# Attention's projections as half pieces in their own bank, three stack buffers, and the last shared groups moved behind the routed phases

### What is the reference?

```python
# attention
qkv = encodings @ attn_W + attn_b
scores = einsum('bhki,bhqi->bhkq', k, q) / sqrt(HS)
scores = where(mask, scores, -10000.0)
prob = softmax(scores, axis=2)                      # over the keys
out = combined.transpose(0, 2, 1, 3).reshape(b, n, d) @ out_W + out_b
x = layernorm(x + out)
# experts
topk_p, topk_i = top_k(softmax(router(x)), 2)
for _ in range(2):
    ctx = concat([integrated, v])                   # v = 0 in the first round
    x_sh, v_sh = inl(gelu(ctx @ shared_w1 + b) @ shared_w2 + b, integrated, v, mu)
    x_r, v_r = inl(experts(ctx, topk_i), integrated, v, mu), weighted and summed over the two
    integrated += halt * (sw * x_sh + (1 - sw) * x_r - integrated)
    v += halt * (sw * v_sh + (1 - sw) * v_r - v)
refined = gelu(integrated @ refine_w1 + b) @ refine_w2 + b
x = layernorm(x + (x + integration_weight * refined))

def inl(ctrl, xs, vs, mu):
    a, b, g = split(ctrl, 3)
    v_next = sigmoid(a) * vs - softplus(b) * (xs - mu)
    return xs + DT * sigmoid(g) * v_next, v_next
```

### Which lines change?

In attention the piece bank (bank 6) is taken from the maxima, which keep two banks. Every projection, turning and output projection of sequences in the middle goes through it in two halves, each at its own wave; queries, keys and values of a sequence are made two sequences ahead, the turned tokens three ahead. There are three query and key stacks, three value and residual buffers, and a stack is loaded whole. The value product of each group of four heads is split into its first key block and the rest, one wave apart. In the experts' part a list of units sets the order: five shared groups, the quads, three shared groups in the first round, and six, the quads, two in the second. The gathers wait for the last quad and no longer for the round's last unit, combines run beside the late shared groups, and the rings for the second round's gathers hold 5 quads (7 before) and 18 tiles (24 before).

```diff
...
+STACKS = 3
...
-        MAIN, MAXIMA, MAX_BANKS, OUTPUTS = 2, 4, 3, 7
+        MAIN, MAXIMA, MAX_BANKS, PIECE, OUTPUTS = 2, 4, 2, 6, 7
...
+        q_stack = [sb(f"q_stack{p}", [P, PAIRS, TOK], F16) for p in range(STACKS)]
+        k_stack = [sb(f"k_stack{p}", [P, PAIRS, TOK], F16) for p in range(STACKS)]
+        values = [sb(f"values{p}", [P, NT, HEADS, VW], F32) for p in range(3)]
...
-        LEAD = 4
-
-        AT_TURN2, AT_OUT3, AT_V, AT_TURN3, AT_X, AT_Q, AT_OUT0, AT_A = 1, 2, 3, 4, 5, 7, 8, 8
-        AT_K, AT_TURN0, AT_O, AT_OUT1, AT_TURN1, AT_MAX, AT_OUT2 = 10, 11, 11, 13, 15, 16, 18
+        LEAD = 5
+        AT_Q, AT_K, AT_V, AT_A, AT_O, AT_M, AT_X = (0, 1), (4, 6), (9, 11), (7, 8), (14, 16), 15, (17, 19)
+        AT_OUT3, AT_OUT0, AT_OUT1, AT_OUT2 = 2, 7, 12, 17
+        AT_TURN2, AT_TURN3, AT_TURN0, AT_TURN1 = 0, 5, 10, 15
+        AT_RSTD, AT_NORM = 19, 1
...
+        PIECES = [(2, "x0"), (2, "x1")]
+        for b in range(SEQS):
+            for k in range(KEYS):
+                for name, at, s in (("q", AT_Q, b + 2), ("k", AT_K, b + 2), ("a", AT_A, b - 1), ("v", AT_V, b + 2),
+                                    ("o", AT_O, b - 1), ("x", AT_X, b + 3)):
+                    if k in at and (ahead(s) if name in "qkvx" else s >= 0):
+                        PIECES.append((s, f"{name}{at.index(k)}"))
+                if k == AT_M and b + 1 < SEQS:
+                    PIECES.append((b + 1, "m"))
+        PIECES.insert(0, (0, "m"))
+        PTH = {key: n for n, key in enumerate(PIECES)}
...
+            def load_stack(s, half):
+
+                stack, rows = ((q_stack[s % STACKS], Q_PARTS), (k_stack[s % STACKS], K_PARTS))[half]
+                for j, part in enumerate(rows):
+                    src = parts_dram[s, half, part].rearrange("m (r a i) n -> a i (m r) n", a=2, i=HS)
+                    for a in range(2):
+                        row = a * HALF + j * HS
+                        sp.dma_start(stack[row:row + HS, :, :], src[a]).then_inc(stack_full[s % STACKS], 16)
...
+            def project_piece(s, kind, c):
+                if kind == "q" and c == 0:
+                    parts_free(s)
+                piece_of(s, f"{kind}{c}")
+                split(kind, c, piece).then_inc(piece_freed, 1)
...
-                    i, use = max_spot(s, wave, a)
-                    dve.wait_ge(max_filled[i], use + 1)
+                    i = a
+                    dve.wait_ge(max_filled[i], max_use(s, wave) + 1)
...
+            def residual_piece(s, c):
+                if c == 0:
+                    dve.wait_ge(x_added, s + 1)
+                dve.wait_ge(piece_filled, PTH[s, f"o{c}"] + 1)
+                tiles = slice(2 * c, 2 * c + 2)
+                v.tensor_tensor(res[:, tiles, :].rearrange("p t d -> p (t d)"), piece,
+                                xo[s % 3][:, tiles, :].rearrange("p t d -> p (t d)"), ALU.add).then_inc(piece_freed, 1)
+                dve.wait_ge(piece_freed, PTH[s, f"o{c}"] + 1)
+                if c:
+                    v.memset(norm["tmp"][:], 0.0).then_inc(res_ready, 1)
...
+            def turn_piece(s, name, c, src):
+                piece_free(s, f"{name}{c}")
+                for t in range(NT):
+                    last = t_.transpose(piece[:, t * P:(t + 1) * P], src[:, t, c * P:(c + 1) * P], ident[:])
+                last.then_inc(piece_filled, 1)
...
+            def project_piece(s, kind, m):
+                if kind == "q" and m == 0:
+                    piece_taken(s, "x1")
+                piece_free(s, f"{kind}{m}")
+                projected(piece, kind, m).then_inc(piece_filled, 1)
...
+                    wait(pe, max_freed[a], max_use(s, wave))
+                    banks.append((ps[:, MAXIMA + a, :], max_filled[a]))
...
+            def outputs(b, g, half):
+
+
+                if half == 0:
+                    pe.wait_ge(probs_masked, 5 * (4 * b + g + 1))
+
+                    if b or g:
+                        pe.wait_ge(attn_ready, 4 * b + g)
+                    else:
+                        pe.wait_ge(bias_o_ok, 1)
                 first = 6
-                for i in range(NT):
+                for i in ((0,), range(1, NT))[half]:
...
+                    if k in (AT_OUT2, AT_OUT2 + 1):
+                        outputs(b, 2, k - AT_OUT2)
+                    if b and k in AT_A:
+                        if k == AT_A[0]:
+                            pe.wait_ge(attn_ready, 4 * b)
+                        turn_piece(b - 1, "a", AT_A.index(k), attn)
+                    if ahead(b + 2) and k in AT_V:
+                        project_rows_piece(b + 2, "v", AT_V.index(k), xT, value_weights)
+                    if b and k in AT_O:
+                        if k == AT_O[0]:
+                            piece_taken(b - 1, "a1")
+                        project_rows_piece(b - 1, "o", AT_O.index(k), attnT, out_weights)
+                    if b + 1 < SEQS and k == AT_M:
+                        turn_maxima(b + 1)
+                    if ahead(b + 3) and k in AT_X:
+                        turn_x_piece(b + 3, AT_X.index(k))
...
-        CBS, CB2S = 6, 24
-        B_RING, D_RING = 5, 7
+        CBS, CB2S = 6, 18
+        B_RING, D_RING = 5, 5
...
+        def shared_h(g):
+
+            if g < EARLY_1:
+                return hl_all[:, 2 * g, :], hl_all[:, 2 * g + 1, :]
+            late = view(vs_flat.bitcast(F16), 2 * g * NT * D, 2, TOK)
+            return late[:, 0, :], late[:, 1, :]
...
-        W_S1, W_B, W_S2, W_D = 0, GROUPS, GROUPS + QUADS, 2 * GROUPS + QUADS
-        EWS = 2 * GROUPS + 2 * QUADS
+        EARLY_1, EARLY_2 = 5, 6
+        UNITS = ([("S1", g) for g in range(EARLY_1)] + [("B", q) for q in range(QUADS)]
+                 + [("S1", g) for g in range(EARLY_1, GROUPS)]
+                 + [("S2", g) for g in range(EARLY_2)] + [("D", q) for q in range(QUADS)]
+                 + [("S2", g) for g in range(EARLY_2, GROUPS)])
+        AT = {unit: n for n, unit in enumerate(UNITS)}
+        W_B, W_S2 = AT["B", 0], AT["S2", 0]
+        B_END, D_END = AT["B", QUADS - 1] + 1, AT["D", QUADS - 1] + 1
+        EWS = len(UNITS)
...
-            pool.wait_ge(ew_done, W_S2)
+            pool.wait_ge(ew_done, B_END)
             for i in range(2):
-                pool.wait_ge(rs_stored[i], 16 * stores_before(W_S2, i))
+                pool.wait_ge(rs_stored[i], 16 * stores_before(B_END, i))
...
-                    pool.wait_ge(ew_done, W_D)
+                    pool.wait_ge(ew_done, AT["S2", GROUPS // 2 - 1] + 1)
...
-            pool.wait_ge(ew_done, EWS)
+            pool.wait_ge(ew_done, D_END)
             for i in range(2):
-                pool.wait_ge(rs_stored[i], 16 * stores_before(EWS, i))
+                pool.wait_ge(rs_stored[i], 16 * stores_before(D_END, i))
...
+            for n in range(W_B, W_S2):
+                if n > W_B:
+                    product1(n - 1)
+                if is_kind(n + 1, "B"):
+                    hidden1(index(n + 1))
+                if is_kind(n + 2, "B"):
+                    turned1(index(n + 2))
+                if is_kind(n, "B"):
+                    relus(n)
+                absolute(n)
+                if n > W_B:
+                    update1(n - 1)
+                if n > B_END:
+                    combine1(n - B_END - 1)
+            product1(W_S2 - 1)
+            update1(W_S2 - 1)
+            COMBINED = W_S2 - B_END - 1
...
+            def combine2(g):
+                dve.wait_ge(pairs_moved[g], 2 * 16 * 2 * NT)
+                for k in range(2):
+                    for t in range(g * NT, (g + 1) * NT):
+                        if k:
+                            then()
+                        v.scalar_tensor_tensor(xs[:, t, 0:D], cb2(t)[:, k, :], nwx[1][:, t, k + 1:k + 2],
+                                               xs[:, t, 0:D], ALU.mult, ALU.add).then_inc(dve_step if k == 0 else comb_done, 1)
...
+                for g in range(3 + 2 * (n - W_S2), min(GROUPS, 5 + 2 * (n - W_S2))):
+                    combine1(g)
+                if n > D_END:
+                    combine2(n - D_END - 1)
...
```

More of the change, by code:

```diff
@@ L270, in spot, with max_use @@
             return n % MAIN, n // MAIN
[L272 to L278, removed]
+        def max_use(s, wave):
+            return KEYS * s + wave
         def max_wave(b, k):
@@ L285, in unit @@
             return ps[:, 2 * i:2 * i + 2, :]
+        piece = ps[:, PIECE, :]
         block = ctx.enter_context(nc.Block())
@@ L300, in _ @@
             sp.wait_ge(consts, 1)
-            for p in range(2):
+            for p in range(STACKS):
                 for a in range(2):
@@ L305, in _, with store_parts @@
                                  lift[:].unsqueeze(1).to_broadcast([2, PAIRS, TOK])).then_inc(wo_in, 16)
[L307 to L325, removed]
+            def store_parts(s, half):
+                sp.wait_ge(parts_ready, 2 * s + half + 1)
+                for part in range(2):
+                    sp.dma_start(parts_dram[s, half, part].rearrange("m f n -> f m n"),
```

(127 more changed lines are left out.)

486 lines of the change are left out of this document (220 added, 266 removed).

### Where does the old version spend its time?

The page is one execution under the profiler, slowest core; times in us unless marked ns, Lnnn a source line. Parts: engine busy times, 40 slices in busy tenths (PEclk is TensorE's granted clock), DMA queues, the critical chain, the costliest instruction groups (busy, mean ns, idle before and its releaser), DMA issues.

```text
span 1394.3 us, 20700 instructions
## 1 busy us (share of the span) xinstructions
PE 973.2 (70%) x6481; PEld 560.3 (40%) x6481; DVE 969.2 (70%) x2488; ACT 855.7 (61%) x1188; POOL 461.9 (33%) x494
## 2 busy tenths in 40 slices
PE   8386776868776775666327767178787888862996
PEld 5032333424242333332115545044455666541664
DVE  3964655565656523696877999549987998984885
ACT  4053544545354452544757989447787999991797
POOL 0121323222322222987600000275434433105750
PEclk9567988889797886866558788679998999995999
DMA  4202121211302104823222555486443544315552
GB/s 134 84 31 77 35 74 55 68 49 60 92 31 62 29 31 132 201 85 129 93 65 76 191 187 172 164 281 218 151 122 104 170 145 143 92 48 164 147 164 76
DMA packets 114000, 154.46 MB, mean 111 GB/s; under 512 B 19456, under 2 KB 89563, under 8 KB 113767
## 3 DMA queue, kind: packets, MB, share of 16 engines
q1 hardware_dynamic: 96490, 99.49, 22.8%
q0 software_dynamic: 17408, 53.64, 12.6%
HBM read 87.53 MB, written 65.22 MB: 110 GB/s over the span
## 4 chain that ended last, share of the span: by engine, by line
DVE 18%; ACT 15%; PE 14%; issue 7%; POOL 4%; DMA 3%; SPq 1%; ACTq 0%; POOLq 0%; DVEq 0%
PE exp_ps L2135 4%; ACT ct L1534 3%; ACT ct L1545 2%; DVE state L1960 2%; DVE rb L1876 2%; DVE rb L1874 2%; POOL xg L1391 2%; PE exp_ps L2113 2%; ACT L1546 2%; DMA rs_dram<-rb 2%; ACT e_xT L1458 1%; DVE ct L1852 1%; POOL xg L1424 1%; DVE rb L1894 1%; ACT ct L1523 1%
## 5 line engine op out<-in xcount | busy, mean ns | idle before, releaser
L594 DVE CUSTOM_DVE_ANT_0 masked<-att_ps,mask_q 128x256 bf16<-128x256 f32 (+3 forms) x512 | 220.8, 487 | 165.5 <-PE att_ps L751 163.7
L528 ACT ACTIVATE probs<-att_ps 128x1024 f32<-128x1024 f32 x160 | 161.4, 1032 | 200.0 <-PE att_ps L756 199.2
L435 POOL TENSOR_SCALAR_AFFINE_SELECT probs<-probs 128x256 f32<-128x256 f32 (+2 forms) x160 | 82.9, 547 | 332.2 <-ACT probs L528 332.2
L1391 POOL DMA_INDIRECT xg<-rs_dram,pos x64 | 71.5, 1117 | 238.3 <-DMA rs_dram<-rb 206.8
L2113 PE MATMUL exp_ps<-e_ident,state 128*128 128x128 f32 x400 | 62.4, 308 | 103.0 <-DVE state L1960 31.8
L2135 PE MATMUL exp_ps<-w_top,h_hl 128*128 (+2 forms) x280 | 85.9, 370 | 63.3 <-issue 31.5
L751 PE MATMUL att_ps<-k_stack,q_stack 48*128 48x256 f16 (+3 forms) x512 | 74.6, 352 | 74.3 <-DVE row_max L594 46.4
L2252 PE MATMUL exp_ps<-e_xT,w 128*128 128x128 f16 x432 | 103.3, 240 | 29.3 <-DVE e_xT L1667 26.0
L826 PE MATMUL att_ps<-probs,values 128*32 128x512 f32 (+3 forms) x1024 | 105.6, 568 | 5.5 <-DVE attn L628 5.3
L2254 PE MATMUL exp_ps<-e_xT,w 128*128 128x128 f16 x432 | 103.5, 240 | 0.0
L2253 PE MATMUL exp_ps<-e_xT,w 128*128 128x128 f16 x432 | 100.6, 234 | 0.0
(11 more groups left out here) (290 smaller groups left out, 2566.3 us busy)
## 6 DMA issues: line engine op xcount, KB each, us to landing
rs_dram<-rb SPq DMA_DIRECT2D x18, 1024.0 KB, 4.5
xg<-xs_dram SPq DMA_DIRECT2D x72, 130.0 KB, 2.1
rs_dram<-rb SPq DMA_DIRECT2D x18, 512.0 KB, 2.9
parts_dram<-parts SPq DMA_DIRECT2D x32, 256.0 KB, 2.5
xv_dram<-state SPq DMA_DIRECT2D x16, 512.0 KB, 4.4
q_stack<-parts_dram SPq DMA_DIRECT2D x96, 64.0 KB, 2.3
k_stack<-parts_dram SPq DMA_DIRECT2D x96, 64.0 KB, 2.3
x_in<-in_L_attn_encodings SPq DMA_DIRECT2D x8, 512.0 KB, 4.3
```

Of the source, the lines that this page charges most:

```text
L528: nc.scalar.activation(probs[:, quad % 2, 2 * wave:2 * wave + 2, :], src, ACT.Exp).then_inc(free, 1)
L594: return v.tensor_tensor_reduce(masked[:, bank, cols], ps[:, MAXIMA + bank, cols], mask_q[:, TOK - n:], 1.0, LOWEST, ALU.add, ALU.max, row ...
L1391: g_.indirect_dma_start(cb1(t)[:, k, :], None, rs1_dram, IndirectOffsetOnAxis(pos[:, 2 * t + k:2 * t + k + 1], 0)).then_inc(cb_full[t % CB ...
```

### How long did it take before?

| what | us |
|---|---|
| time, median of 3 runs | 1400.27 |
| profiled execution, its own time / its span | 1396.11 / 1394.3 |
| busy: TensorE, VectorE, ScalarE, GpSimd | 973.2, 969.2, 855.7, 461.9 |
| from 300 to 360 us (attention): TensorE busy, granted clock | 45.24, 0.89 |
| attention's maxima turned, once a sequence, last five times at | 236.25, 297.89, 358.79, 420.66, 475.26 |
| first-round shared groups; routed quads; gap after them | 645 to 722; 745 to 890; 890 to 930 |
| second-round shared groups; routed quads; gap after them | 930 to 1058; 1070 to 1258; 1258 to 1299 |
| two of the last second-round shared groups: ScalarE's logarithm (L1545) at | 1035.43, 1048.91 (13.48 apart) |
| refining | 1299 to 1394 |

### What did the forecast say?

The prediction took TensorE, with its waits, to set attention's pace and two stretches of the experts' part to be nearly empty. From 1400 us it took 60 and 45 us to reach 1295 us, range 1250 to 1350.

### What happened to the run time?

Run time went down by 4.1%.

The changed kernel takes 1344.78 us (median of four runs, 1337.95 to 1345.68) where the kernel before took 1400.14 us: a ratio of 0.9587, with a 95% interval from 0.9565 to 0.9608 (the two medians by themselves give 0.9605). It is 55.4 us faster, where 105 us had been forecast; the time lies near the upper end of the range from 1250 to 1350 us.

A forecast was written before the change was run, and what follows sets the result against it.

The forecast's parts named there:

- 60 us from attention: Attention: 12 us saved in each of five full sequences, 60 us, with little for the first and the last two.
- 45 us from the groups moved behind the quads: Experts' part: shared groups moved into two nearly empty stretches, counted as 22 and 23 us saved.
- a sequence would come down to 49 us: Steady attention: 60.9 us a sequence falls to 49, estimated from 45 us busy at a better clock plus some waits.
- the engine that sets the pace: Steady attention: TensorE sets the pace, busy about 45 of 60 us at a granted clock near 0.89, the rest waits.
- half pieces in a bank of their own: Attention's projections: they no longer hold a unit of the scores, removing waits behind the residual and the copies; not sized separately.
- the third stack buffer ends the wait for the key stack: Attention: loads come a sequence early, removing TensorE's wait for the key stack's second half, 16.5 us over four sequences.
- "little": Start and end of attention: the first and the last two sequences gain little, beside 60 us from five full ones.
- its way to a slower kernel: Two maxima banks: 13.0 us of waits grows to about 1 us in each of 160 waves, near 1420 us; slower 0.05.
- nearly empty stretches behind the quads: Experts' part: 40 us with VectorE busy 17.0, and 41 us with 19.63, taking moved groups of 26 and 27 us.
- 22 and 23 us: Experts' part: savings from three first-round and two second-round groups, counted below 26 and 27 us for combines and pipeline fill.

### Why the forecast of a gain was right and its size was not

The main cause of the measured gain is the pace of attention's sequences in the middle. There TensorE sets the pace, and the change took its waits out: over 240 us it had stood 16.5 us before the key stack, 10.8 before the residual and 5.9 before the projections' copies, and after the change only the last kind is left, 3.9 us; this outweighs the wait for a maxima bank, which grew from 13.0 to 27.1 us. With fewer pauses its granted clock rose from 0.88 to 0.94. A sequence takes 49.3 us for 60.9, 69.3 us in six sequences. With attention's change alone the kernel takes 1355.8 us for 1400.8.

The forecast was a sum of two terms, 60 us from attention and 45 us from the groups moved behind the quads. They came out at 45.0 and 11.0 us. That the time still lies in the forecast's range, 1250 to 1350 us, owes more to the width of the range than to the second term.

Point by point:

- That a sequence would come down to 49 us was right (49.3, of them 42.3 busy and 7.0 waits). So was the choice of the engine that sets the pace: VectorE does the same work and is fuller, and TensorE's waits for it are the only large ones left. That half pieces in a bank of their own would remove the waits behind the residual and the copies agrees with the rows (10.8 us to none, 5.9 to 3.9), but no run takes the pieces by themselves.
- That the third stack buffer ends the wait for the key stack, taken for a wait for the stack's second half, was the wrong reason. With three stacks alone, loaded whole, the kernel before takes 1437.1 us, and the wait is 37.5 us for 16.5 in the same stretch. The wait was for the first half: the time from the projection of the keys at wave 10, through DRAM, to their first use at wave 16 (the loads are issued 2.1 us behind the last store, and the waiting product starts 1.8 us behind the last load). The change projects them at waves 4 and 6, and only then has the third buffer a use, since by the kernel's text the other two are still being read. The Trainium skill, DMA: Bandwidth & Descriptors, section Rules for kernel authors, says to issue a transfer early and wait on its semaphore late; the two traces agree, with 16.5 us of such waits before and none after in the same 240 us.
- That the first and the last two sequences would give "little" was the first mis-sized term. The second turning of the maxima comes 32.5 us later than before, the six sequences after it win 69.3 us, and the end of attention another 4.9: 41.7 us in the profiled executions for the forecast's 60. At the start the wait for both maxima banks acts on every wave, 2.18 us a wave for 1.54; the forecast had named this wait only as its way to a slower kernel. With each bank waited for just before its own products, which are then issued bank after bank, the wave comes to 1.48 us, the first turning from 89.9 to 80.4 us and the time from 1344.8 to 1320.9 us. So no run shows that the missing bank cost anything by its size: 23.9 us were lost to a wait for two banks where one would do. The other part of the late start is the new order: TensorE stood 9.99 us before a stack that is now loaded whole, with the second sequence's projections, which used to fill that time, put between the waves (10.4 us). Loading whole alone, in the kernel with three stacks, moved the first turning by 4.2 us.
- That the three first-round groups and the two second-round groups, moved into the nearly empty stretches behind the quads, would save 22 and 23 us was the second mis-sized term, and the larger one: together the moves gave 11.0 us for 45. The busy time of an engine over a stretch was read as room. But VectorE's list in these stretches also holds the combines, which wait for gathers, and a product behind such a combine waits with it. Putting the three first-round groups back in front costs 13.2 us, not 22: they save 23.8 us there, but lengthen the stretch behind by 10.1 us and the quads by 2.0 us. Putting the two second-round groups back in front, with one combine behind each group again, does not cost 23 us: the kernel takes 1338.5 us for 1344.8, a gain that is not clear of noise (the changed kernel's runs go from 1337.95 to 1345.68). By the traces the groups take 20.5 us in front, and 25.2 us where the change put them. Of those, 9.4 us are two combines and a gather's wait ahead of the second round's first product, 5.4 the last quads' steps, and 10.4 the end, where a combine that waits 5.66 us for a gather stands ahead of the last group's product and the refining starts later by as much.
- The parts nearly add up. Attention gives 45.0 us, the first round's move 13.2 and the second's -6.3 by the medians: 51.9 of the 55.4 us measured. The runs of one kernel spread over several us, and the moves need not be independent.

What stays open: the second round's -6.3 us were taken with the pairing of the combines, not parted from it. If the 9.4 us ahead of its first product belong to the pairing, the move itself takes 15.8 us for 20.5 and gains some 5 us (an estimate from the table's differences). The changed order without the pairing was not tried, nor the half pieces without the earlier projection, the earlier projection without the third stack, or three banks waited for one by one.

### What carries over to other kernels?

A wait on a transfer says when its data was late, not why: follow it back to the instruction that made the data before you call it a buffer too few, since a buffer helps only if the producer can also start earlier. Where two engines pass banks to each other, look at what each wait covers: two banks filled and read one by one kept a reader busy here (VectorE 15.3 of 16 us), and the same two banks waited for together cost 0.7 us a wave, which shows where there is no other work in between, at the start above all. Work moved into an idle stretch is absorbed only if nothing in the engines' lists there waits for the same late data: price it from the order of the lists, not from the idle share.

### What did the runs show of the hardware that was not expected?

The products of a wave's two halves read different partitions of the stacks (48 each), and were issued in turn, bank against bank. At the start of attention a wave's four products so took 0.61 us; issued one bank after the other they took 0.61 us for each bank, 1.2 to 1.3 us a wave. Issued in turn, the two halves had overlapped. At the start the loss does not show in the time: the waves ran at VectorE's pace, 1.48 us apart, with VectorE busy 15.30 of the 16 us from 64 to 80 us (10.63 in the changed kernel). In the middle TensorE is busy 44.3 us a sequence in place of 42.3 (221.36 us of the 241.09 between the third and the eighth turning, at a granted clock of 0.93 for 0.94), and later sequences still took 48.2 us (174.94 to 416.03 us, five sequences) for 49.3, since the wait for VectorE to free a bank fell from 27.1 to 10.1 us from 180 to 420 us. So the gain there is what the shorter wait leaves after the lost overlap.

And the start of attention cost more than its waits: from 50 to 110 us the granted clock of the changed kernel was 0.60, near the lower of its two levels (1.2 of 2.4 GHz), behind short matmuls with a wait of 1.5 to 1.6 us before each wave, and a wave's four products took 0.61 us there for 0.38 us later. The kernel before shows nearly the same, 0.66 in that stretch, so this is little of the difference between the two.
